# A place of its own for half of the folds' output weights, output pieces in place of two query pieces, and a reordered load queue

**Profiler page.** How to read it: one execution, slowest core, us unless ns; L and a number is a source line. 1 busy time by engine, 2 the same in 40 slices (tenths; PEclk the granted TensorE clock), 3 DMA queues, 4 the chain that set the end, 5 groups by cost and what they waited for, 6 DMA issues and landing times.

```text
span 294.4 us, 4520 instructions; the slowest of 8 cores (285.6 to 294.4 us)
## 1 busy us (share of the span) xinstructions
PE 261.5 (89%) x1698; PEld 206.1 (70%) x1698; DVE 171.1 (58%) x434; ACT 149.3 (51%) x266; POOL 62.4 (21%) x83
## 2 busy tenths in 40 slices
PE   6999999879988899806999999998886999899996
PEld 6777676448988755705999899995465884574655
DVE  4160568994766657062367798669895325933411
ACT  1334457866347466602576798795544322442521
POOL 2060356540220105006002101122042001320000
PEclk9999999999999999965599999999999999999999
DMA  7999999586003099970002000440660000000001
GB/s 147 302 317 344 342 284 194 176 270 224 3 0 145 16 302 227 325 274 0 2 0 72 24 1 2 144 141 3 220 263 1 2 0 0 0 2 0 0 1 36
DMA packets 7063, 35.38 MB, mean 120 GB/s; under 512 B 1313, under 2 KB 2593, under 8 KB 4674
## 3 DMA queue, kind: packets, MB, share of 16 engines
q1 hardware_dynamic: 7042, 35.10, 38.4%
HBM read 34.84 MB, written 0.26 MB: 119 GB/s over the span
## 4 chain that ended last, share of the span: by engine, by line
PE 64%; DVE 12%; DMA 8%; ACT 6%; issue 5%; POOL 3%; SPq 1%; DVEq 0%; ACTq 0%; POOLq 0%
PE ps_out L817 12%; DMA arena_c<-in_f_d 8%; PE ps_out L632 6%; PE ps_piece L584 5%; PE ps_piece L558 4%; PE ps_piece L642 3%; PE ps_score L1014 3%; PE ps_out L1033 3%; PE ps_extra L651 2%; PE ps_extra L1014 2%; POOL arena_d L411 2%; PE ps_score L970 2%; PE ps_extra L970 2%; PE ps_piece L517 2%; PE ps_score L679 1%
## 5 line engine op out<-in xcount | busy, mean ns | idle before, releaser
L396 POOL TENSOR_TENSOR rstd<-var_eps,neghalf 128x1 f32<-128x1 f32 x20 | 11.5, 576 | 90.3 <-DVE var_eps L1401 88.4
L411 POOL TENSOR_TENSOR arena_d<-arena_d 96x512 f32<-96x512 f32 x16 | 20.2, 1269 | 31.6 <-DVE arena_d L1547 30.8
L402 POOL TENSOR_TENSOR attn_at<-attn_at,srec 128x512 f32<-128x512 f32 (+1 forms) x16 | 15.6, 988 | 30.5 <-DVE srec L1438 30.5
L1545 DVE TENSOR_TENSOR arena_d<-ps_extra,arena_d 96x512 f32<-96x512 f32 x16 | 10.9, 680 | 16.1 <-PE ps_extra L651 15.7
L1075 ACT ACTIVATE xnT<-ps_piece 128x256 f32<-128x256 f32 x16 | 6.0, 381 | 27.9 <-PE ps_piece L498 27.7
L1149 ACT ACTIVATE arena_a<-arena_a,first,lut_step 128x512 f32<-128x512 uint8 (+1 forms) x27 | 19.5, 773 | 0.0
L1075 ACT ACTIVATE arena_d<-ps_piece 128x512 f32<-128x512 f32 (+1 forms) x20 | 10.1, 504 | 17.5 <-PE ps_piece L642 8.4
L498 PE MATMUL ps_piece<-ident,xn 128*128 128x128 f32 x32 | 6.8, 295 | 12.3 <-DVEq L1413 10.5
L1149 ACT ACTIVATE values_at<-arena_a,first,lut_step 128x512 f32<-128x512 uint8 (+1 forms) x24 | 17.3, 757 | 0.1
L1139 ACT ACTIVATE attn_at<-attn_at 128x512 f32<-128x512 f32 (+2 forms) x20 | 10.8, 542 | 12.2 <-DVE attn_at L1431 12.2
L642 PE MATMUL ps_piece<-xnT,arena_a 128*128 128x256 f32 x64 | 15.7, 387 | 1.1 <-ACT c L1075 0.7
(11 more groups left out here) (263 smaller groups left out, 619.5 us busy)
## 6 DMA issues: line engine op xcount, KB each, us to landing
arena_b<-in_a_kcq SPq DMA_DIRECT2D x2, 2304.0 KB, 27.1
arena_b<-in_a_wq SPq DMA_DIRECT2D x4, 1024.0 KB, 11.5
arena_b<-in_a_wo SPq DMA_DIRECT2D x4, 1024.0 KB, 5.5
arena_a<-in_a_q SPq DMA_DIRECT2D x8, 448.0 KB, 14.5
arena_b<-in_f_gu SPq DMA_DIRECT2D x1, 2304.0 KB, 8.6
arena_a<-in_f_idx SPq DMA_DIRECT2D x1, 2144.0 KB, 10.1
arena_b<-in_a_wo SPq DMA_DIRECT2D x1, 2048.0 KB, 23.5
arena_c<-in_f_d SPq DMA_DIRECT2D x2, 1024.0 KB, 23.3
```

The lines of the kernel that those rows point to most:

```text
L402: pool.tensor_tensor(a3, a3, srec[:, i, since:until].unsqueeze(2).broadcast_to([P, until - since, L]), ALU.mult)\
L411: pool.tensor_tensor(rot[:, h % ROTS], prod_cos[:, h % 2], prod_sin[:, h % 2], ALU.add).then_inc(rotated, 1)
```

**Timings so far.**

| what | before |
|---|---|
| time, median of three | 296.74 us |
| the profiled execution | 296.15 us, span of its slowest core (core 4) 294.4 us |
| spans of the 8 cores | 285.6 (core 5) to 294.4 us |
| mean granted TensorE clock | 0.965 (core 4), 0.988 (core 5) |
| busy share, core 4 | PE 89%, DVE 58%, ACT 51%, POOL 21% |
| chain that ended last | PE 64%, DVE 12%, DMA 8%, ACT 6%, issue 5% |
| L1640 on core 5 | starts at 122.9 us, VectorE idle 6.4 us before it |
| L498's longest wait on core 5 | 6.6 us |
| granted clock on core 5, 130 to 136 and 136 to 142 us | 0.63 and 1.00 |

**Reference program.**

```python
# latent attention of layers 0, 1 and 3 (16 heads, K = 128, D_C = 64, D_CQ = 192; layer 0 also rotates q_big)
q_hk = (hidden_q @ Wq.T).reshape(b, s, H, K)
q_big = einsum('bshk,hkq->bshq', q_hk, w_kc_q)
q_r = einsum('bshq,hqr->bhsr', q_big, W_qr)
k_r = einsum('bld,hdr->bhlr', kv_rope, W_kr)
attn = softmax(einsum('bhsr,bhlr->bhsl', q_r, k_r))
ctx_c = einsum('bhsl,bld->bhsd', attn, kv_rope)
ctx_lat = einsum('bhsd,hkd->bshk', ctx_c, w_kc_kv)
out = ctx_lat.reshape(b, s, H * K) @ Wo.T
# feed-forward part of layer 1
x_norm = layer_norm(x, in_gamma, in_beta)
thought = x_norm[:, -1, :] @ agg_w + agg_b
for _ in range(4):
    t = layer_norm(thought, pn_gamma, pn_beta)
    t = gelu(t @ d1_w + d1_b)
    thought = thought + (t @ d2_w + d2_b)
out = x + sigmoid(x @ gate_w + gate_b) * ((thought @ bc_w + bc_b)[:, None, :])
out = layer_norm(out, out_gamma, out_beta)
```

**Change tried.** A new tile `wo_first` (8 KB of each partition) holds the first half of `wo` for layers 1 and 3; the second half goes where the first half of `wq` was. `fold` is split in two generators, `fold` (up to the keys) and `fold_out` (the values), so that they can be taken up separately; `slot_used` is replaced by `wq_used` and `wo_used`. SyncE loads layer 1's first `wo` half without a wait, behind the thoughts' small weights and ahead of `idx` and layer 1's `wq`; it issues `qk3` and `kcq3` before the second `wo` half, and loads layer 3's `wq` halves in the other order with the first `wo` half between them. In the thoughts `FILL` puts two output pieces where two query pieces were; the two query pieces left over come behind the thoughts, ahead of the third output piece. The parts of the diff left out call `fold_out` where `fold` was called, on TensorE and ScalarE alike, in the same order.

```diff
@@ -131,6 +131,7 @@
+    wo_first = sb("wo_first", [P, HB, D])
...
@@ -248,6 +249,7 @@
+    wq_used, wo_used = sem("wq_used"), sem("wo_used")
...
@@ -306,7 +308,7 @@
-    FILL = [2, 1, 1, 2, 1] + [0, 0, 0, 1, 1, 1, 1, 0]
+    FILL = [(2, 0), (1, 0), (1, 0), (2, 0), (1, 0)] + [(0, 0), (0, 0), (0, 0), (0, 1), (1, 0), (0, 1), (1, 0), (0, 0)]
...
@@ -347,6 +349,7 @@
         load("f1", f1_rows[:, :, :], a["f1_rows"])
+        load("wo1_0", wo_first[:, :, :], a["a1_wo"][:, 0:HB, :])
...
@@ -356,26 +359,27 @@
         for g in range(HALVES):
             sp.wait_ge(slot_used, 1 + g)
             load_half("wq", 1, g)
-        for g in range(HALVES):
-            sp.wait_ge(slot_used, 3 + g)
-            load_half("wo", 1, g)
         sp.wait_ge(qk_used, 1)
         load("qk3", wb["qk"], a["a3_qk"])
         sp.wait_ge(kcq_used, 1)
         load("kcq3", wb["kcq"], a["a3_kcq"])
+        sp.wait_ge(wq_used, 1)
+        load("wo1_1", wb["w"][:, 0:HB, :], a["a1_wo"][:, HB:H, :])
         sp.wait_ge(outs, 2 * TB)
         load("f1d", f1["d1"], a["f1_d1"])
         load("f1d", f1["d2"], a["f1_d2"])
-        for g in range(HALVES):
-            sp.wait_ge(slot_used, 5 + g)
-            load_half("wq", 3, g)
+        sp.wait_ge(wq_used, HALVES)
+        load_half("wq", 3, 1)
+        sp.wait_ge(wo_used, 1)
+        load("wo3_0", wo_first[:, :, :], a["a3_wo"][:, 0:HB, :])
+        sp.wait_ge(wo_used, 2)
+        load_half("wq", 3, 0)
         sp.wait_ge(outs, 3 * TB)
         for k in ("wq", "wout", "wkv", "causal", "blocks"):
             load("a2", a2w[k], a[f"a2_{k}"])
-        for g in range(HALVES):
-            sp.wait_ge(slot_used, 7 + g)
-            load_half("wo", 3, g)
-        sp.wait_ge(slot_used, 10)
+        sp.wait_ge(wq_used, HALVES + 1)
+        load("wo3_1", wb["w"][:, 0:HB, :], a["a3_wo"][:, HB:H, :])
+        sp.wait_ge(wo_used, 4)
         load("f3", f3["gu"], a["f3_gu"])
         load("f3", f3["down"], a["f3_down"])
         for n, t in enumerate(TILES):
...
@@ -529,7 +535,7 @@
             for g in range(HALVES):
-                latent = latents(g)
+                latent_of[n] = latents(g)
...
@@ -587,19 +593,19 @@
                         piece(mm)
                         yield
 
-            moved(latent)
+        def fold_out(n):
+
+            moved(latent_of[n])
             for p2 in range(PAIRS // 2):
-                if n == 0:
-                    arrived(pe, "wo0")
-                else:
-                    arrived(pe, f"wo{n}_{p2 // 2}")
+                half = p2 // 2
+                arrived(pe, f"wo{n}_{half}" if n else "wo0")
 
                 def mm(o):
                     for j in range(2):
                         for s in range(2):
                             h = 2 * (2 * p2 + j) + s
-                            ins = pe.matmul(o[s * L:(s + 1) * L, j * D:(j + 1) * D], lat[:, h, :], wb["w"][:, h, :],
-                                            start=True, stop=True)
+                            w = wb["w"][:, h, :] if n == 0 else (wo_first, wb["w"])[half][:, h - half * HB, :]
+                            ins = pe.matmul(o[s * L:(s + 1) * L, j * D:(j + 1) * D], lat[:, h, :], w, start=True, stop=True)
                     return ins
                 piece(mm)
                 yield
...
@@ -758,8 +764,9 @@
 
-        def attention1(fold1):
-            go(fold1, 3)
+        def attention1(fold1, out1):
+            go(fold1)
+            go(out1, 2)
             turned = turn_tokens(1)
             moved(turned)
             unit_scores(1, 0)
...
@@ -768,10 +775,9 @@
             moved(turned)
             for u in range(1, 4):
                 unit_scores(1, u)
-            go(fold1)
+            go(out1)
             turned = [turn_probs(1, half) for half in range(HALVES)]
-            go(fold1)
-            assert next(fold1, None) is None
+            go(out1)
             output(1, values[1], (turned[-1], pieces.n))
 
         def attention3():
...
@@ -802,7 +808,9 @@
             WIDE = 128
 
             def meanwhile():
-                go(fold3, next(fill))
+                folds, outputs = next(fill)
+                go(fold3, folds)
+                go(out3, outputs)
 
             def products(at, w, cols, src, chunks, width=1):
 
...
@@ -881,7 +889,8 @@
             pe.matmul(ps_out[1][:, 0:D], onesrow[:, :], f1_rows[:, 1, :], start=False, stop=True).then_inc(outs, 1)
-            go(fold3, 3)
+            go(fold3, 2)
+            go(out3)
 
         def context_projections():
             arrived(pe, "a2")
...
@@ -926,8 +935,7 @@
-            go(fold3)
-            assert next(fold3, None) is None
+            go(out3)
             moved(turned)
             queried = queries(1)
             turned = turn_tokens(0)
...
@@ -1117,13 +1126,15 @@
                         if kc == KD - 1:
-                            settled(slot_used)
+                            settled(wq_used)
                         yield
+
+        def fold_out(n):
             for p2 in range(PAIRS // 2):
                 piece(values[n][:, 2 * p2:2 * p2 + 2, :], lambda o: o[:, :].rearrange("p (j d) -> p j d", j=2),
                       gates[:, n:n + 1], ACT.Identity)
                 if p2 % 2:
-                    settled(slot_used)
+                    settled(wo_used if n else slot_used)
                 yield
 
         def go(steps, n=1):
```

More of the change, by code:

```diff
@@ L500, in turn_tokens @@
             return piece(mm)
+        latent_of = {}
         def fold(n):
@@ L633, in output, with rotated_attention @@
             ins.then_inc(outs, 1)
-        def rotated_attention(fold0, fold1):
+        def rotated_attention(fold0, out0, fold1):
             def hidden_queries(hp):
@@ L711, in rotated_attention @@
             turn_back(PAIRS - 2)
-            go(fold0)
+            go(out0)
             pair_scores(PAIRS - 1)
-            go(fold0)
+            go(out0)
             turn_back(PAIRS - 1)
-            go(fold0, 2)
+            go(out0, 2)
             go(fold1)
@@ L787, in attention3, with ffn_thought @@
             output(0, values[3], behind)
-        def ffn_thought(fold3):
+        def ffn_thought(fold3, out3):
             arrived(pe, "f1")
@@ L900, in context_projections, with causal_attention @@
             piece(mm)
-        def causal_attention(fold3):
+        def causal_attention(out3):
             def queries(t):
@@ L1056, in _ @@
         fold0, fold1, fold3 = fold(0), fold(1), fold(3)
-        rotated_attention(fold0, fold1)
+        out0, out1, out3 = fold_out(0), fold_out(1), fold_out(3)
+        rotated_attention(fold0, out0, fold1)
         ffn_ternary(fold1)
-        attention1(fold1)
-        ffn_thought(fold3)
-        causal_attention(fold3)
+        attention1(fold1, out1)
+        ffn_thought(fold3, out3)
+        causal_attention(out3)
         ffn_table()
@@ L1260, in _ @@
         turn_tokens(0)
-        exponents(lambda: go(fold1), lambda: go(fold1), share)
+        exponents(lambda: go(out1), lambda: go(out1), share)
         def gate(t):
@@ L1267, in _, with meanwhile @@
         fill = iter(FILL)
-        go(fold3, next(fill))
+        def meanwhile():
+            folds, outputs = next(fill)
+            go(fold3, folds)
+            go(out3, outputs)
+        meanwhile()
         turn_tokens(1, signal=True)
         load_table(ACT.Gelu)
-        go(fold3, next(fill))
-        go(fold3, next(fill))
+        meanwhile()
+        meanwhile()
         share()
-        go(fold3, next(fill))
+        meanwhile()
         share()
-        go(fold3, next(fill))
+        meanwhile()
         for n in range(THOUGHTS):
```

**Outcome.** Change in run time: -5.5%.

The changed kernel takes 280.02 us (median of four runs: 279.73, 279.87, 280.17 and 320.8 us) against 296.31 us for the kernel before, run beside it. The ratio is 0.9447, with a 95% interval of 0.9418 to 0.9475. Like the one of 320.8 us, some executions of every kernel here ran with a lower clock on a pair of cores or on a whole die and took 11 to 41 us more; their times are left out of the ratios, the ranges and the medians of the kernel before, and of such an execution only cores of the other die are read.

A forecast was written before the change was run, and what follows sets the result against it. The prediction took the late load of the thoughts' weights, which VectorE and through it TensorE wait for, as the bound. From 296.7 us it took 10 (wait), 6 (clock) and 0.5 (swap): 280.2 us, between 276.5 and 286.0 us.

The forecast's parts named there:

- The wait: VectorE's wait for the thoughts' weights ahead of their sum vanishes, so TensorE reaches the thoughts' first transpose 10 us earlier.
- The clock: TensorE from 134.6 to about 148.9 us: without the idle stretch the clock stays up, 6 us less.
- The swap of two query pieces against two output pieces: In the thoughts up to 1.4 us less, behind them 0.6 us back on TensorE; about 0.5 us gained.
- The step that failed: SyncE's queue: wo's own place lets qk3 and kcq3 issue at about 77 and 82 us, once layer 1's fold used its inputs.
- The strongest way to a slower time: Extra 1 MB ahead of idx and wq makes layer 1's query pieces wait at 82.6 us: about 299 us, slower 0.03.

**Why the prediction was right, and where it was not.**

The prediction was 280.2 us, in a range of 276.5 to 286.0 us, and the change measured 280.02 us.

**The main cause.** The gain is one wait taken away and the half clock that followed it. On the slowest core VectorE stood 10.3 us (6.4 us on the fastest) in front of the sum over the thoughts' weights, which stands ahead of tile 1's norm in its order; TensorE waited 10.5 us for that norm and then ran at half clock for about 14 us. After the change the sum starts at 116.97 us without a wait, and the thoughts' first transpose 10.23 us earlier. The stretch from there to the first product with the thoughts' weights `d1` takes 10.92 instead of 16.61 us. That is 15.9 of the 16.5 us of span.

**The wait, forecast as 10 us: right, 10.23 us.** The prediction placed the issues of `qk3`, `kcq3` and the second `wo` half at 77, 82 and 88 us and the landing of the weights near 107 us; they were at 77.05, 80.71 and 88.12 us, and the landing about 7.1 us after issues at 98.1 us and just behind it, near 106 us. How a full queue delays its last load is seen in one number: the same 2 MB took a median of 23.3 us to land before and 7.1 us after. Over the eight cores the four load orders of these runs took 6.2 to 8.5, 9.2 to 11.9, 12.0 to 15.7 and 20.1 to 23.4 us, growing with what was issued shortly ahead. By the Trainium skill, "DMA: Bandwidth & Descriptors", section "Queues, rings and completion order", each DMA engine takes the descriptors of a ring in order. These landing times agree.

**The clock, forecast as 6 us: right, 5.69 us.** Half of the 14.3 us at 0.50 would be 7.1 us; the prediction took one off for short vector steps. The 14.3 us are those of one core. Three cores of eight had 12.6 to 14.3 us at 0.50 behind the wait and lost 5.2 to 5.7 us by it, the other five had 3.6 to 5.5 us and lost 1.1 to 1.9 us. The cause was tested with the load left late and 38 idle matmuls put into TensorE's wait: where they covered it, the granted clock stayed at 1.00 and the stretch took 10.77 us, and on a core where 2.34 us of the wait were left, it fell to 0.50 and the stretch took 16.61 us. The Trainium skill, "TensorE: Matmul & The Clock Gate", section "HAM oscillation — how this bites in real kernels", prices such time as the throttled time multiplied by (1 - 1.2/2.4); that would be an estimate of 7.1 us here. The measured 5.69 us is less, since the same groups of matmuls took 1.4 to 1.9 times as long at 0.50 and not twice (0.85 against 0.61 us, 3.68 against 1.97 us).

**The swap of two query pieces against two output pieces, forecast as 0.5 us: right in sum, not in its terms.** The thoughts were to save up to 1.4 us and the stretch behind them to give 0.6 us back, which would be up to 0.8 us. In the traces the thoughts saved 0.69 us, since the shorter piece left TensorE waiting 0.41 us for VectorE once; the stretch behind gave 0.38 us back; and 0.39 us came again a little later, where a wait for ScalarE shrank from 1.00 to 0.50 us. With the swap alone undone, the way from the thoughts' first transpose to the end was 154.0 to 154.1 us on all eight cores against 153.3 to 153.5 us with it. The time was 281.4 to 282.1 us against 279.9 to 280.3 us of a kernel with the swap on the same chip; the rest of that difference arose before the thoughts, where the swap changes nothing.

**The step that failed: "With wo's first half in a place of its own, qk3 and kcq3 can be issued as soon as the fold of layer 1 has used its inputs".** The prediction counted place and order as one cause. The two loads of layer 3's weights, `qk3` and `kcq3`, can be issued then without the new place too, since nothing but their rank in the queue held them. With only these two loads moved ahead of the `wo` halves, and neither place nor swap, the kernel took 280.2 and 280.5 us (281.9 us in a run on another chip). With the place and the swap but those loads back behind the second `wo` half, it took 279.9 to 280.3 us. The weights landed at about 113 and 115 us, and VectorE needs them at 116.9 us: the change moved them 21 us forward where 10 would do, and each half of it was enough. As far as the wait goes, the 8 KB per partition of the new place bought nothing that the order did not. By the program its use is that it holds layer 3's first `wo` half while both halves of `wq` are still to be read, which this order of the pieces needs; no run tried the swap without it.

**What the prediction did not ask.** It took the late load alone for the cause. With the load left as late (23.0 us to land, past 125 us) and only VectorE's sum moved behind the steps that TensorE waits for, together with its use on GpSimd, the kernel took 280.7 to 281.2 us. The wait was a matter of order on the engine as much as of order in the queue.

The strongest way to a slower time, that 1 MB more ahead of layer 1's `wq` would make its query pieces wait at 82.6 us, did not come: they start at 82.75 us after 0.48 us of idle time behind ScalarE, as before.

**What to carry to other kernels.**

Follow a wait of the busiest engine through the in-order engine that feeds it: here TensorE waited for a norm, and the norm for a sum of weights that nobody needed yet, so that moving either the sum behind the norm or two loads in the queue was worth 4 to 5%. A load needs only to land before its first reader; once it does, further ways of bringing it forward are worth nothing, so they should be tried one at a time. And count a long wait of TensorE with what follows it, core by core: 10.2 us of waiting cost the slowest core 15.9 us, and another core that waited as long 11.7 us.

**What the runs showed of the hardware that was not expected.**

With 38 idle matmuls in the wait, a rest of 2.34 us in front of the transpose was enough for the granted clock to fall from 1.00 to 0.50, straight after 9.8 us of uninterrupted matmuls: it fell at 136.2 us, as the rest ended, the transpose took 0.69 us instead of 0.44 us, and the clock was back at about 150 us. A core with 2.23 us of rest and another 0.47 us just behind the transpose fell as well, from 136.7 to about 147 us. Two cores that had only the 0.47 us kept 1.00. So a wait shortened from 10 to 2 us can win the difference and nothing of the clock.

How long the clock stayed down once TensorE worked again did not go with how long it had waited. The eight cores of the kernel before run the same program and differed by 8.8 us in span (285.6 to 294.4 us). Up to 4.3 us of it is when their weights landed (VectorE starts the sum between 122.95 and 127.24 us), and up to 4.6 us is the stretch from the transpose to the first `d1` product, which took 12.0 to 12.8 us on five cores and 16.1 to 16.6 us on three. By the mean clock of windows of 3 and 6 us, 0.50 lasted 3.6 to 5.5 us behind the start of the transpose on the five and 12.6 to 14.3 us on the three, though TensorE was busy 6.00 of 6.00 us in the windows from 136 us on. Core 2, one of the three, had waited 6.7 us; core 7, one of the five, 10.4 us. What decides between the two stays open. With the wait gone all eight spans lie within 0.5 us of each other.
